# GNN message passing with residual layer norm: the byte cast of x moves from GpSimd to ScalarE, one-hots are copied as integers, and three engines take their work in another order

**Profile.** The page is one execution under the profiler, slowest core; times in us unless marked ns, Lnnn a source line. Parts: engine busy times, 40 slices in busy tenths (PEclk is TensorE's granted clock), DMA queues, the critical chain, the costliest instruction groups (busy, mean ns, idle before and its releaser), DMA issues.

```text
span 431.9 us, 15841 instructions
## 1 busy us (share of the span) xinstructions
PE 358.3 (83%) x5756; PEld 288.1 (67%) x5756; DVE 402.9 (93%) x1030; ACT 321.2 (74%) x879; POOL 287.3 (67%) x298
## 2 busy tenths in 40 slices
PE   3039899888798998998988898888998997978992
PEld 2026777766676776786766677777876775767771
DVE  6728999998999999999999999999999989999995
ACT  1026888787678887888878788788887987878882
POOL 6786877767767877768685786777787577643100
PEclk9999999999999999999999999999999999999996
DMA  7346568768588877967876877796686687767313
GB/s 156 65 73 130 122 130 221 159 143 165 143 193 188 167 158 172 223 150 153 187 167 154 187 152 155 169 217 153 148 175 163 156 188 160 159 164 193 91 44 101
DMA packets 164946, 66.87 MB, mean 155 GB/s; under 512 B 94525, under 2 KB 164866, under 8 KB 164866
## 3 DMA queue, kind: packets, MB, share of 16 engines
q1 hardware_dynamic: 153706, 59.62, 59.0%
q0 software_dynamic: 6272, 4.83, 8.3%
q10 hardware_dynamic: 4888, 1.38, 1.5%
HBM read 38.46 MB, written 27.33 MB: 152 GB/s over the span
## 4 chain that ended last, share of the span: by engine, by line
DVE 51%; issue 17%; POOL 14%; PE 7%; DMA 6%; SPq 3%; ACT 0%; ACTq 0%; DVEq 0%; POOLq 0%
POOL rows L824 11%; DVE onehot L1197 8%; DVE total L1155 7%; DVE ys L1172 7%; DVE ys L1231 7%; DVE msg_rest L1178 6%; DVE sq_total L1215 6%; DVE ys L1164 5%; DVE msg_low L1185 4%; DMA out_dram<-ys 4%; POOL x_bytes L839 3%; DMA rows<-in_x_dram,src_cols 2%; PE bank L913 2%; DVE rstd L1223 2%; SPq L763 2%
## 5 line engine op out<-in xcount | busy, mean ns | idle before, releaser
L824 POOL DMA_INDIRECT rows<-in_x_dram,src_cols x196 | 199.2, 1016 | 50.5 <-issue 46.4
L1004 ACT ACTIVATE onehot_t<-bank 128x384 bf16<-128x384 bf16 (+1 forms) x261 | 119.9, 497 | 26.0 <-PE bank L930 25.8
L839 POOL CAST x_bytes<-xs 128x864 bf16<-128x864 uint8 (+1 forms) x88 | 85.6, 974 | 67.6 <-DMA xs<-in_x_dram 60.7
L1197 DVE TENSOR_SCALAR onehot<-node_of,cat 128x384 bf16<-128x384 f16 x260 | 107.0, 414 | 9.9 <-DMA cat<-edge_table 9.9
L913 PE MATMUL bank<-msg,onehot 128*128 128x48 bf16 (+1 forms) x782 | 69.9, 185 | 37.5 <-DVE msg_low L1185 34.6
L913 PEld LDWEIGHTS bank<-msg,onehot 128*128 128x128 bf16 (+1 forms) x782 | 61.4, 96 | 44.4 <-DVE msg_low L1185 41.2
L930 PE MATMUL bank<-ident_b,onehot 128*128 128x128 bf16 (+1 forms) x782 | 74.3, 223 | 19.1 <-DVE onehot L1197 18.1
L895 PEld LDWEIGHTS bank<-xs,onehot_t 128*128 128x128 bf16 (+1 forms) x782 | 55.4, 96 | 50.7 <-issue 43.2
L992 ACT ACTIVATE cat_t<-bank 128x384 f32<-128x384 f32 (+1 forms) x88 | 42.8, 486 | 53.6 <-PE bank L924 53.5
L967 PE MATMUL bank<-cat_t,w 128*128 128x384 f32 (+1 forms) x176 | 76.2, 515 | 0.0
L960 PE MATMUL bank<-w2c,hid_t 128*128 128x48 f32 x522 | 71.4, 273 | 0.0
(11 more groups left out here) (102 smaller groups left out, 614.1 us busy)
## 6 DMA issues: line engine op xcount, KB each, us to landing
out_dram<-ys SPq DMA_DIRECT2D x43, 432.0 KB
xs<-in_x_dram SPq DMA_DIRECT2D x41, 432.0 KB, 4.3
cat<-edge_table SPq DMA_DIRECT2D x261, 40.5 KB
edge_table<-rows SPq DMA_DIRECT2D x65, 121.5 KB, 2.9
rows<-in_x_dram,src_cols POOLq DMA_INDIRECT x196
rows<-in_edge_attr_dram SPq DMA_DIRECT2D x28, 96.0 KB
xs<-in_x_dram ACTq DMA_DIRECT2D x2, 432.0 KB, 5.7
rows<-in_edge_attr_dram ACTq DMA_DIRECT2D x1, 384.0 KB, 4.3
```

Source lines behind the costliest of these rows:

```text
L824: pool.indirect_dma_start(rows[:, t, 0:D], None, x[:, :], bass.IndirectOffsetOnAxis(ap=src_cols[:, t:t + 1], axis=0)).then_inc(xsrc_in[s], 16)
L839: pool.tensor_copy(x_bytes[0:n, g % CAST_SLOTS, 0:m * PIECES].rearrange("p (m c) -> p m c", c=PIECES), low).then_inc(x_cast, 1)
L1004: act.activation(onehot_t[0:n, v % SMALL, k, 0:jj * P], onehot_ps[k % 2][0:n, 0:jj * P], ACT.Copy).then_inc(onehot_t_ready, 1)
L1197: made = dve.tensor_scalar(onehot[:, v, k, 0:n * jj], nodes[:, 0:n * jj], float((first_block(g) + k) * BLOCK), cat[:, v, k, P:P + 1], ALU. ...
```

**Starting point.**

- median of 3 runs: 432.73 us (430.08 to 434.11)
- the profiled execution: 433.63 us, span 431.9 us
- TensorE (PE) busy: 358.3 us (83%)
- weight loads (PEld): 288.1 us (67%)
- VectorE (DVE) busy: 402.9 us (93%)
- ScalarE (ACT) busy: 321.2 us (74%)
- GpSimd (POOL) busy: 287.3 us (67%)
- granted TensorE clock, mean: 0.987
- HBM traffic: 38.46 MB read, 27.33 MB written

**Reference program.**

```python
# x: [100000, 48] f32; src, dst: [25000] int32 node numbers, sorted by dst; edge_attr: [25000, 32] f32
# W1: [128, 128], b1: [128], W2: [128, 48], b2: [48]
def _L0_gnn_ref(x, edge_index, edge_attr, W1, b1, W2, b2):
    src, dst = (edge_index[0], edge_index[1])
    x_i = x[dst]
    x_j = x[src]
    tmp = jnp.concatenate([x_i, x_j, edge_attr], axis=1)
    h = jax.nn.relu(tmp @ W1 + b1)
    msg = h @ W2 + b2
    return jax.ops.segment_sum(msg, dst, num_segments=N_NODES)

def _layernorm(x, axis=-1, eps=1e-05):
    m = jnp.mean(x, axis=axis, keepdims=True)
    v = jnp.var(x, axis=axis, keepdims=True)
    return (x - m) / jnp.sqrt(v + eps)

x = _layernorm(x + _L0_gnn_ref(x, edge_index, edge_attr_32, W1, b1, W2, b2), axis=-1)
```

**Patch.** GpSimd's queue holds only the gathers, one after another. The cast of the low bytes of x (`cast_bytes`) is done by ScalarE, as an activation, one group ahead of the fetch. ScalarE copies the turned one-hots from PSUM as 192 32-bit integers for each partition instead of 384 bf16 numbers. TensorE's fetch waits for each block's one-hot instead of for all of a group. The lists of stages of TensorE, ScalarE and VectorE have a new order, the square comes one group earlier in ScalarE's list, and `total` gets 8 slots instead of 2.

```diff
--- before.py
+++ after.py
@@ -32,7 +32,6 @@
 CAST_SLOTS = 4
 GROUP = 3
 GROUPS_FIRST = 2
-LEAD = 4
 STORE_AHEAD = 1
 ATTR_AHEAD = 6
 EARLY_GROUPS = 8
@@ -534,7 +533,7 @@
         x_bytes = sb("x_bytes", [P, CAST_SLOTS, SD * PIECES], BF16)
         ys = sb("ys", [P, BODY, SD])
         sq = sb("sq", [P, SMALL, SD])
-        total = sb("total", [P, SMALL, SUPER * J])
+        total = sb("total", [P, BODY, SUPER * J])
         sq_total = sb("sq_total", [P, SMALL, SUPER * J])
         std = sb("std", [P, SMALL, SUPER * J])
         rstd = sb("rstd", [P, SMALL, SUPER * J])
@@ -824,29 +823,9 @@
                 pool.indirect_dma_start(rows[:, t, 0:D], None, x[:, :], bass.IndirectOffsetOnAxis(
                     ap=src_cols[:, t:t + 1], axis=0)).then_inc(xsrc_in[s], 16)
 
-            def tiles_for(v):
-
-                return min(EC, GROUP * GROUPS_FIRST - (-v * GROUP * BODY_GROUPS // BODY))
-
-            def cast_bytes(g):
-
-                n, blocks, jj = shape_of(g)
-                v, m = g % BODY, blocks * jj * D
-                pool.wait_ge(x_in[v // PAIR], x_landed(g))
-                if g >= CAST_SLOTS:
-                    pool.wait_ge(xdst_done, g - CAST_SLOTS + 1)
-                low = flat_of(xs, g, v).bitcast(U8).rearrange("p (m c) -> p m c", c=4)[:, :, 0:PIECES]
-                pool.tensor_copy(x_bytes[0:n, g % CAST_SLOTS, 0:m * PIECES].rearrange("p (m c) -> p m c", c=PIECES),
-                                 low).then_inc(x_cast, 1)
-
             pool.wait_ge(src_placed, 1)
-            gathered = 0
-            for g in range(NS):
-                for gathered in range(gathered, tiles_for(g + LEAD)):
-                    gather_xsrc(gathered)
-                gathered = tiles_for(g + LEAD)
-                cast_bytes(g)
-            assert gathered == EC
+            for t in range(EC):
+                gather_xsrc(t)
             pool.wait_ge(general_done, 1)
             needed = pool.value_load(general[0:1, 0:1], min_val=0, max_val=1)
             with pool.If(needed > 0):
@@ -888,8 +867,8 @@
                 n, blocks, jj = shape_of(g)
                 high, low = upper_half(flat_of(xs, g, v)), x_bytes[0:n, g % CAST_SLOTS, :]
                 pe.wait_ge(x_cast, g + 1)
-                pe.wait_ge(onehot_t_ready, first_block(g) + blocks)
                 for k in range(blocks):
+                    pe.wait_ge(onehot_t_ready, first_block(g) + k + 1)
                     for j in range(jj):
                         m, selected = k * jj + j, onehot_t[0:n, g % SMALL, k, j * P:(j + 1) * P]
                         pe.matmul(xdst_ps[:, k * D:(k + 1) * D], selected, high[:, m * D:(m + 1) * D],
@@ -967,8 +946,8 @@
                 pe.matmul(hid_ps[:, 0:blocks * P], w1[:, :], cat_t[:, v % SMALL, 0:blocks * P],
                           start=True, stop=True).then_inc(hid_done, 1)
 
-            walk(((0, fetch_xdst), (2, sums), (0, turn_cat), (-1, turn_onehots), (1, messages), (-1, turn_last_onehot),
-                  (0, hidden)))
+            walk(((0, fetch_xdst), (2, sums), (1, messages), (0, turn_cat), (-1, turn_onehots), (0, hidden),
+                  (-1, turn_last_onehot)))
             pe.wait_ge(general_done, 1)
             needed = pe.value_load(general[0:1, 0:1], min_val=0, max_val=1)
             with pe.If(needed > 0):
@@ -1001,7 +980,7 @@
             def copy_block(g, v, k):
                 n, blocks, jj = shape_of(g)
                 act.wait_ge(onehot_turned, first_block(g) + k + 1)
-                act.activation(onehot_t[0:n, v % SMALL, k, 0:jj * P], onehot_ps[k % 2][0:n, 0:jj * P],
+                act.activation(onehot_t[0:n, v % SMALL, k, 0:jj * P].bitcast(I32), onehot_ps[k % 2][0:n, 0:jj * P].bitcast(I32),
                                ACT.Copy).then_inc(onehot_t_ready, 1)
 
             def copy_onehots(g, r, v):
@@ -1034,14 +1013,25 @@
                 act.wait_ge(summed, g + 1)
                 act.activation(flat_of(sq, g, v % SMALL), flat_of(ys, g, v), ACT.Square).then_inc(squared, 1)
 
+            def cast_bytes(g, r, v):
+
+                n, blocks, jj = shape_of(g)
+                m = blocks * jj * D
+                act.wait_ge(x_in[v // PAIR], x_landed(g))
+                if g >= CAST_SLOTS:
+                    act.wait_ge(xdst_done, g - CAST_SLOTS + 1)
+                low = flat_of(xs, g, v).bitcast(U8).rearrange("p (m c) -> p m c", c=4)[:, :, 0:PIECES]
+                act.activation(x_bytes[0:n, g % CAST_SLOTS, 0:m * PIECES].rearrange("p (m c) -> p m c", c=PIECES),
+                               low, ACT.Copy).then_inc(x_cast, 1)
+
             def root(g, r, v):
                 n, blocks, jj = shape_of(g)
                 act.wait_ge(sq_totalled, g + 1)
                 act.activation(std[0:n, v % SMALL, 0:blocks * jj], sq_total[0:n, v % SMALL, 0:blocks * jj], ACT.Sqrt,
                                bias=eps[0:n, 0:1], scale=1.0 / D).then_inc(std_ready, 1)
 
-            walk(((1, relu), (0, place_xdst), (3, square), (0, copy_cat), (-1, copy_onehots), (1, copy_msg), (-1, copy_last_onehot),
-                  (3, root)))
+            walk(((1, relu), (0, place_xdst), (3, root), (-1, cast_bytes), (1, copy_msg), (0, copy_cat), (-1, copy_onehots),
+                  (2, square), (-1, copy_last_onehot)))
             act.wait_ge(general_done, 1)
             needed = act.value_load(general[0:1, 0:1], min_val=0, max_val=1)
             with act.If(needed > 0):
@@ -1152,7 +1142,7 @@
             def total_x(g, r, v):
                 n, blocks, jj = shape_of(g)
                 dve.wait_ge(x_in[v // PAIR], x_landed(g))
-                dve.tensor_reduce(total[0:n, v % SMALL, 0:blocks * jj], by_node(xs, g, v), AX_X, ALU.add).then_inc(totalled, 1)
+                dve.tensor_reduce(total[0:n, v, 0:blocks * jj], by_node(xs, g, v), AX_X, ALU.add).then_inc(totalled, 1)
 
             def centre(g, r, v):
 
@@ -1162,7 +1152,7 @@
                 if g >= BODY:
                     dve.wait_ge(y_out[v // PAIR], 16 * r)
                 dve.scalar_tensor_tensor(out=by_node(ys, g, v),
-                                         in0=total[0:n, v % SMALL, 0:m].unsqueeze(2).broadcast_to([n, m, D]),
+                                         in0=total[0:n, v, 0:m].unsqueeze(2).broadcast_to([n, m, D]),
                                          scalar=-1.0 / D, in1=by_node(xs, g, v), op0=ALU.mult, op1=ALU.add).then_inc(centred, 1)
 
             def add_sums(g, r, v):
@@ -1230,8 +1220,8 @@
                 y = by_node(ys, g, v)
                 dve.tensor_tensor(y, y, rstd[0:n, t, 0:m].unsqueeze(2).broadcast_to([n, m, D]), ALU.mult).then_inc(normed, 1)
 
-            walk(((2, add_sums), (0, total_x), (3, total_squares), (0, centre), (1, less_high_msg), (-2, first_onehot),
-                  (1, less_middle_msg), (-2, second_onehot), (3, invert), (-2, third_onehot), (3, scale)))
+            walk(((3, total_squares), (-2, first_onehot), (0, total_x), (2, add_sums), (3, invert), (3, scale),
+                  (-2, second_onehot), (1, less_high_msg), (-2, third_onehot), (1, less_middle_msg), (0, centre)))
             dve.wait_ge(general_done, 1)
             needed = dve.value_load(general[0:1, 0:1], min_val=0, max_val=1)
             with dve.If(needed > 0):
```

**Predicted.** VectorE was taken to set the pace before the change and TensorE after it, at 4.1 us a group. 37 + 88 x 4.1 = 398 us, plus 2 us for transfers, gave 400 us, range 384 to 417.

**After the run.** The edit saved 5.2% of the run time.

The changed kernel takes 409.25 us (median of 4 runs, 408.4 to 409.96), the kernel before beside it 431.4 us: a ratio of 0.948, 95% interval 0.942 to 0.954. Medians are over all runs of a kernel, ratios over its fast runs only, so a ratio can differ a little from the quotient of two medians. The profiled execution took 408.79 us, with a span of 406.7 us and a mean granted clock of 0.993.

A forecast was written before the change was run, and what follows sets the result against it.

The forecast's parts named there:

- The stall, as predicted: VectorE while GpSimd casts: one one-hot takes 0.96 us beside 0.31 and 0.25, one msg_rest 1.41 beside 0.30.
- 4.42 us, of which about 0.68 is that stall: VectorE's eleven instructions of the group beginning at 199.57, start to start: 4.42 us, about 0.68 of it stretching beside GpSimd's cast.
- 3.74 us without it: VectorE's group from start to start once GpSimd no longer casts: 3.74 us instead of 4.42.
- the gathers beside which VectorE runs at full rate remain: GpSimd keeps its gathers after the cast leaves, and these were claimed not to slow VectorE.
- TensorE becomes the tightest; I add little waiting: 4.1 us a group.: TensorE, about 3.85 us a group from start to start, sets the pace; with a little waiting, 4.1 us a group.
- ScalarE's terms: On ScalarE: cast 0.95 us, integer copies save about 0.14 to 0.18 us on each of three; work 3.2 to 3.7 us.
- The 37 us around the 88 groups: Start and end of the kernel, outside the steady groups: some 37 us, kept in the forecast sum.
- the figure forecast: Share of the transfers, claimed to rise from 0.77 to about 0.84.
- the 2 us that were added: Allowance of 2 us on the total for the higher share of the transfers.

**Why the prediction came close, and which of its terms were off.**

**The main cause of the gain** is that GpSimd's byte cast no longer holds up VectorE, which cost about 0.60 us of each group of 4.50, together with narrow one-hot copies that make room for that cast on ScalarE. With the cast put back on GpSimd and all else as changed, the kernel took 443.3 us, 1.020 of the kernel before. In the old order of work, the cast alone moved to ScalarE gave a ratio of 0.993, the integer copies alone 0.989, and both 0.948 (0.941 to 0.956), which is the ratio of the full change (0.942 to 0.954; 0.937 when it was repeated on another chip). So once the cast is moved and the copies are narrow, the reordering, the largest part of the diff, adds no gain that is clear of these intervals; one of up to about 1% is not excluded. It is not without effect: with the cast on ScalarE and bf16 copies the new orders took the ratio from 0.993 to 0.971, and with the cast on GpSimd and integer copies from 0.989 to 1.020.

**The stall, as predicted.** The forecast read from two instructions that VectorE is held up while GpSimd casts. The whole trace before bears it out: from 60 to 380 us the 38 one-hots whose record overlaps a cast average 968 ns, the other 175 average 297; for the centring (ys<-total,xs, with two inputs in SBUF) it is 983 against 595, for the reductions 589 against 588. With the cast back on GpSimd, VectorE's scaling averaged 865 ns in place of 608, and one of them, with a cast in it, took 1.92 us. The Trainium skill, SBUF — State Buffer, section "SBUF: two separate sides", describes this: VectorE and GpSimd share a port pair under an exclusive lock, which a VectorE instruction needs in a two-port mode, or with two SBUF inputs against a GpSimd instruction that reads SBUF. These traces agree in kind: what stretched were the one-hot (16-bit, one tensor in SBUF) and the instructions with two SBUF inputs, one of them by 1.3 us beside a cast of 0.91; the reduction was not held. The same section of the Trainium skill says that the instruction that starts first gets the pair. The records do not show that: the scaling of 1.92 us starts 0.53 us ahead of the cast's record and still ends 0.48 us after it.

**The size of the stall was nearly right, but less of it turned into time.** The step "4.42 us, of which about 0.68 is that stall" came from one group. With the cast on ScalarE, the old order and integer copies, one-hots averaged 297 ns, msg_rest 303 and the centring 602, where the kernel before had 416, 417 and 726: 0.60 us a group. A group fell by only 0.30 us, from 4.50 to 4.20, as TensorE's path came next. The gain of 32.7 us that was forecast came out as 22.2 us.

**"3.74 us without it" did not carry over to the new order.** That was VectorE's group from start to start in the old order, and there it holds: the shortest group in the trace before took 3.76 us. In the new order the shortest of the changed kernel took 3.93 us, and a usual one takes 4.09 us, with one one-hot stretched to 0.47 us:

```profile
199.28 0.31 DVE L1187 TENSOR_SCALAR onehot<-node_of,cat 128x384 bf16<-128x384 f16 x1
...
200.69 0.59 DVE L1205 TENSOR_REDUCE sq_total<-sq 128x9 f32<-128x432 f32 x1
201.21 0.47 DVE L1187 TENSOR_SCALAR onehot<-node_of,cat 128x384 bf16<-128x384 f16 x1
201.59 0.58 DVE L1145 TENSOR_REDUCE total<-xs 128x9 f32<-128x432 f32 x1
202.10 0.59 DVE L1162 TENSOR_TENSOR ys<-bank,ys 128x432 f32<-128x432 f32 x1
202.62 0.20 DVE L1213 RECIPROCAL rstd<-std 128x9 f32<-128x9 f32 x1
202.85 0.61 DVE L1221 TENSOR_TENSOR ys<-ys,rstd 128x432 f32<-128x432 f32 x1
203.37 0.32 DVE L1187 TENSOR_SCALAR onehot<-node_of,cat 128x384 bf16<-128x384 f16 x1
```

Most of the 0.17 us between 3.76 and 3.93 is the reciprocal: with the scaling that needs it right behind, it takes 0.23 us from start to start, where it took 0.12 with a one-hot between. The rest of VectorE's longer group is in the one-hots. They averaged 399 ns while GpSimd gathered (60 to 274 us) and 312 ns afterwards (280 to 380 us). The forecast that "the gathers beside which VectorE runs at full rate remain" held in the old order (296 and 297 ns in these two stretches, with the cast on ScalarE and integer copies) and failed in the new one. It was not what set the changed kernel's pace, for a group took 4.20 us in both stretches, though VectorE was 98% busy over the steady part.

**"TensorE becomes the tightest; I add little waiting: 4.1 us a group."** The engine was right, by a small margin over VectorE, and the waiting too small. That is the term that missed: 0.1 us a group is some 9 us of the 9.25 between 400 and 409.25. Of the 4.20 us, 0.24 are its wait for cat_t (the joined features of the edges, turned, which the hidden layer multiplies), about 0.18 its wait for the third one-hot (a start 0.22 us behind the last in place of 0.04), and the remaining 3.8 its own work. That ScalarE was not the limit, though an unbroken ScalarE chain stood in the chain of waits, was shown by cutting its cast from 921 to 276 ns: 409.7 us, no change. That the wait for cat_t counted was shown by turning cat, the joined features, ahead of the messages: 403.3 us beside 410.6 us on one chip. Only 0.08 us of the 0.24 came back over the steady part, as VectorE, at about 4.1 us beside the gathers, is the next limit. In a second trace of the changed kernel some 60% of the chain of waits from 60 to 350 us already ran through VectorE, so the two are close to a tie.

**ScalarE's terms** held well enough. The cast took 0.92 us where 0.95 was estimated, a copy of one-hots 331 in place of 498 ns, a saving of 0.17 where 0.14 to 0.18 was said. The Trainium skill, ScalarE: Activation LUTs, section "What ACT_TABLE_LOAD costs", states 186 ns plus 0.833 ns an element for an activation whose scale and bias are immediates; an estimate from that page of the Trainium skill is 906, 346 and 506 ns for 864, 192 and 384 elements, and the trace has 921, 331 and 498. What the forecast did not see is how much hung on the narrow copies: with bf16 copies and all else as changed the kernel took 421.9 us, with ScalarE busy for 289.4 of 290 us.

**Start and end, and the transfers.** The 37 us around the 88 groups stayed about that (406.7 - 88 x 4.20 = 37.1). The share of the transfers rose to 0.84, the figure forecast. Whether they cost the 2 us that were added is not shown.

**What stays open.** In the old order with the cast moved alone, the ring that held it at 4.49 us ran through the cast. With bf16 copies the new orders took the ratio from 0.993 to 0.971; which of the new lists did that, and whether a better place for the cast would do it in the old order, was not tried. Nor was it measured why the new order with the cast on GpSimd is slower than the kernel before; VectorE's longer group in that order (the shortest 3.94 against 3.76 us from start to start) fits, but is only argued. How the order of the work decides whether a gather stretches a one-hot is open too.

**What to carry to other kernels.**

A cast on GpSimd was paid for by VectorE here, in instructions that looked slow for no reason of their own. To find such a stall, compare each group's mean with its shortest form, look at what GpSimd did in those microseconds, and size the stall from means rather than from one loop. Then ask what the next engine allows: of 0.60 us of stall a group only 0.30 turned into time. Moving the work pays only if the engine that takes it has room on the ring (the chain of waits that closes from one group to the next), not only in its busy time; halving the elements of a neighbouring copy by reading pairs of bf16 as integers made that room here. When two engines wait for each other, the chain of waits shows one of several equal ways: shrink the suspect and see whether the time moves.

**What the runs showed of the hardware that was not expected.**

- GpSimd's gathers can stretch VectorE's one-hots too, depending on the order of the work: in the new order to 399 ns beside 312 ns after the last gather, in the old order not at all (296 and 297 ns). It is less than a cast does: after the last gather of the kernel before, with casts still running (380 to 410 us), they took 442 ns.
- ScalarE copies of 192 int32 from PSUM to SBUF took 331 ns, copies of the same bytes as 384 bf16 numbers 498 ns: the time went with the number of elements.
- An instruction of VectorE that was held up had the hold in its duration, not in the idle time before it: in the kernel before VectorE showed 313.97 of 320 us busy and hardly a wait.
